# An adaLN block of attention and ternary feed-forward: product groups in four parts over pairs of steps, four exponential tiles, bias columns loaded first, a wider feed-forward order

**Profile.** One profiled execution on the slowest core, in us unless ns is written; L12 is line 12 of the kernel. 1 busy time (PEld: TensorE's weight loads), 2 busy tenths in 40 slices (PEclk: granted clock), 3 DMA queues, 4 the chain that ended last, 5 costly groups with the idle time before them and its releaser, 6 DMA issues.

```text
span 789.7 us, 11792 instructions; the slowest of 8 cores (780.6 to 789.7 us)
## 1 busy us (share of the span) xinstructions
PE 626.7 (79%) x3073; PEld 273.5 (35%) x3073; DVE 381.7 (48%) x760; ACT 398.3 (50%) x468; POOL 93.1 (12%) x192
## 2 busy tenths in 40 slices
PE   2973479889779797598789988899788788767965
PEld 2951234444333232233333332333233233222322
DVE  2121434654675487456522455556224553332486
ACT  1210352323566245254587665566767888666142
POOL 4500211111223102010100110000000000000020
PEclk9997789999888999699999998999999999898987
DMA  8999658655577651144402311315100012010102
GB/s 256 309 169 245 129 156 183 172 168 143 139 200 242 116 130 22 56 76 114 100 8 24 47 33 35 106 33 122 36 8 3 8 61 88 7 36 32 54 26 81
DMA packets 39580, 78.45 MB, mean 99 GB/s; under 512 B 14527, under 2 KB 20575, under 8 KB 38112
## 3 DMA queue, kind: packets, MB, share of 16 engines
q0 software_dynamic: 13056, 39.87, 23.7%
q1 hardware_dynamic: 26464, 37.84, 16.3%
HBM read 82.22 MB, written 10.02 MB: 117 GB/s over the span
## 4 chain that ended last, share of the span: by engine, by line
PE 54%; ACT 13%; DVE 11%; issue 10%; DMA 7%; SPq 4%; POOL 0%; DVEq 0%; ACTq 0%; POOLq 0%
PE p_o L637 13%; ACT sP L1058 9%; PE p_f L564 8%; PE p_s L616 8%; PE p_f L575 7%; PE p_f L695 6%; PE p_f L651 5%; DMA sx_first<-x 3%; SPq L1241 3%; DMA wma<-wma 2%; PE p_f L587 2%; DVE sam L961 2%; ACT ssum L1071 1%; PE p_o L543 1%; DMA sden<-ssum 1%
## 5 line engine op out<-in xcount | busy, mean ns | idle before, releaser
L1058 ACT ACTIVATE sP<-p_s 128x1024 bf16<-128x1024 f32 (+1 forms) x320 | 275.0, 895 | 233.2 <-PE p_s L616 208.8
L637 PE MATMUL p_o<-sP,sV 128*65 128x512 bf16 (+3 forms) x640 | 153.3, 363 | 10.4 <-DVE sP L896 5.1
L616 PE MATMUL p_s<-sQ,sK 64*128 64x512 bf16 (+3 forms) x640 | 102.6, 364 | 48.9 <-ACT sP L1058 35.5
L896 DVE TENSOR_TENSOR sP<-sP,sE 128x480 bf16<-128x480 bf16 (+2 forms) x152 | 52.6, 360 | 115.8 <-ACT sP L1058 114.5
L564 PE MATMUL p_f<-hT,wqk_s 128*128 128x512 bf16 x368 | 86.5, 382 | 4.8 <-DVE sK L792 4.3
L637 PEld LDWEIGHTS p_o<-sP,sV 128*65 128x65 bf16 x640 | 58.5, 113 | 90.2 <-issue 66.2
L575 PE MATMUL p_f<-wv_s,hT 128*128 128x512 bf16 x240 | 64.1, 419 | 16.0 <-ACT hT L1091 13.3
L616 PEld LDWEIGHTS p_s<-sQ,sK 64*128 64x128 bf16 x640 | 26.8, 94 | 133.1 <-issue 131.8
L695 PE MATMUL p_f<-wf_s,qT 128*128 128x512 bf16 x208 | 56.5, 421 | 16.7 <-DVE qT L986 16.7
L651 PE MATMUL p_f<-wo_s,sQ 128*128 128x512 bf16 x213 | 52.1, 389 | 0.0
L564 PEld LDWEIGHTS p_f<-hT,wqk_s 128*128 128x128 bf16 x368 | 35.1, 98 | 47.9 <-issue 9.7
(11 more groups left out here) (127 smaller groups left out, 621.1 us busy)
## 6 DMA issues: line engine op xcount, KB each, us to landing
wmb<-wmb POOLq DMA_DIRECT2D x32, 512.0 KB, 8.7
wqk_s<-wqk POOLq DMA_DIRECT2D x40, 256.0 KB, 5.3
wma<-wma POOLq DMA_DIRECT2D x8, 1024.0 KB, 22.7
x<-x SPq DMA_DIRECT2D x15, 512.0 KB, 3.6
out<-x SPq DMA_DIRECT2D x15, 512.0 KB, 2.6
sx<-x SPq DMA_DIRECT2D x11, 512.0 KB, 5.5
wst<-wo SPq DMA_DIRECT2D x8, 512.0 KB, 8.4
srb<-drec SPq DMA_DIRECT2D x31, 128.0 KB
```

The source lines that it names most:

```text
L616: m = e.matmul(p_s[s % 2][:, 512 * hb + qoff:512 * (hb + 1)], sK[o:o + 64, kt // 4, d, 128 * (kt % 4):128 * (kt % 4 + 1)], sQ[qc % 2][o:o ...
L637: m = e.matmul(p_o[0:65, 512 * hb + qoff:512 * (hb + 1)], sV[:, kt, 2 * d + hb, :], sP[:, s % 3, hb, qoff:512], start=(kt == 0), stop=(kt ...
L896: e.tensor_mul(sP[:, s % 3, :, lo:lo + width], sP[:, s % 3, :, lo:lo + width], sE[:, 2 * d:2 * d + 2, skip:skip + width]).then_inc(v_p, 1)
L1058: e.activation(sP[:, s % 3, :, qoff:512], p_s[s % 2][:].rearrange("p (h j) -> p h j", h=2)[:, :, qoff:512], AF.Exp, bias=EXPB, scale=F1).t ...
```

**Starting point.**

| what | value |
|---|---|
| time, median of 3 runs (range) | 792.27 us (788.77 to 828.47) |
| the profiled execution, its own time | 791.28 us |
| its span, slowest core (all cores) | 789.7 us (780.6 to 789.7) |
| PE busy | 626.7 us, 79% of the span |
| ACT busy, DVE busy | 398.3 us (50%), 381.7 us (48%) |
| mean granted PE clock | 0.928 |
| chain that ended last, by engine | PE 54%, ACT 13%, DVE 11%, issue 10%, DMA 7% |

**Reference program.**

```python
mod = silu(c) @ wmod                         # six rows of 1024: sa, ca, ga, sb, cb, gb
ga, gb = sign(ga) * max(|ga|, 0.25), sign(gb) * max(|gb|, 0.25)      # sign(0) is 1
h = layernorm(x) * (1 + ca) + sa
q, k, v = h @ Wq.T + bq, h @ Wk.T + bk, h @ Wv.T + bv
sim = q k^T + bias[bucket(i - j)] * SCALE    # causal; the bucket is constant for i - j >= 113
x = x + ga * ((softmax(sim) @ v) @ Wo.T + bo)
h = layernorm(x) * (1 + cb) + sb
h = clip(round(h * 127 / rowmax|h|), -128, 127) * rowmax|h| / 127
x = x + gb * (h @ w_ternary.T * scale + bias)
```

**Change tried.** Groups (K, Q, V, O, F, MG, WB) that lie between the steps are cut into four parts of two products (`_parts`); `_spread` deals the parts over pairs of steps, stage 0 included, with a first pair of a head pair weighted 1.0, 1.5, 2.0 and 2.0 in the four stages. Tiles 4 and 5 of the input are normed behind the first exponentials and no longer ahead of them. The outputs of V and T1 follow their group at once on their engine. The order inside `_feed_forward` puts more work between the links of a tile. `sP` has four places, `ssum` sits on partition 64, `cAr` shares its room. The columns `sbkc` and `sbqc` are loaded at the very start of SP's queue. `values`, `rows`, `bias_row`, `projected` and `ternary` take `first, end` as `keys_or_queries` does; `projected` waits for the scaled attention output ahead of its first product.

```diff
...
 
     t = 4 * qc
     b = [list(x) for x in between]
-    return [("O", t, 0), ("O", t, 1), *b[0],
-            ("O", t + 1, 0), ("Z2", t), ("O", t + 1, 1), *b[1], ("H2", t),
-            ("O", t + 2, 0), ("Z2", t + 1), ("QZ", t), ("O", t + 2, 1), *b[2], ("H2", t + 1), ("B", t),
-            ("T2", t), ("Z2", t + 2), ("F", t, 0), ("QZ", t + 1), ("F", t, 1), ("H2", t + 2), ("B", t + 1), *b[3],
-            ("T2", t + 1), ("F", t + 1, 0), ("QZ", t + 2), ("F", t + 1, 1), ("B", t + 2), *b[4],
-            ("O", t + 3, 0), ("O", t + 3, 1), *b[5],
-            ("T2", t + 2), ("Z2", t + 3), ("F", t + 2, 0), ("F", t + 2, 1), ("H2", t + 3),
-            *b[6], ("QZ", t + 3), ("B", t + 3), *b[7], ("T2", t + 3), ("F", t + 3, 0), ("F", t + 3, 1)]
+    return [("O", t, 0), ("O", t, 1), *b[0], ("O", t + 1, 0), ("Z2", t), ("O", t + 1, 1), ("H2", t),
+            ("O", t + 2, 0), ("Z2", t + 1), ("QZ", t), ("O", t + 2, 1), ("H2", t + 1), ("B", t), *b[1],
+            ("T2", t), ("QZ", t + 1), ("Z2", t + 2), *b[2], ("H2", t + 2), ("B", t + 1),
+            ("T2", t + 1), ("F", t, 0), ("F", t, 1), ("QZ", t + 2), ("T2", t + 2), ("B", t + 2),
+            ("F", t + 1, 0), ("F", t + 1, 1), *b[3], ("O", t + 3, 0), ("O", t + 3, 1),
+            ("F", t + 2, 0), ("Z2", t + 3), ("F", t + 2, 1), ("H2", t + 3), *b[4], ("QZ", t + 3), *b[5],
+            ("T2", t + 3), ("B", t + 3), *b[6], ("F", t + 3, 0), ("F", t + 3, 1)]
 
 
 def _last_feed_forward(t):
...
     return [("V", t, 0), ("V", t, 1)]
 
 
-COST = {"T1": 0.7, "K": 1.74, "Q": 1.74, "V": 1.74, "O": 1.74, "F": 1.74, "T2": 0.7, "MG": 2.0, "WB": 1.74}
-
-
-def _spread(seq, slots, first_weight):
-
-
-    hold = MULTIPLY[STEPS[slots[0]][0]]
+COST = {"T1": 0.6, "T2": 0.6}
+PARTS = 4
+
+
+def _parts(seq):
+
+    out = []
+    for item in seq:
+        if item[0] in COST:
+            out.append((item, COST[item[0]]))
+        elif item[0] in PSUM_KINDS:
+            out += [(("part", item, i), 0.435) for i in range(PARTS)]
+        else:
+            out.append((item, 0.0))
+    return out
+
+
+def _spread(seq, qc, first_weight):
+
+
+    slots = [s for s, step in enumerate(STEPS) if step[0] == qc and s % 2 == 0]
     weight = [first_weight if STEPS[s][2] == 0 else 1.0 for s in slots]
-    total = sum(COST.get(i[0], 0.0) for i in seq)
+    todo = _parts(seq)
+    total = sum(cost for _, cost in todo)
     out = {s: [] for s in slots}
-    todo = list(seq)
     done, upto = 0.0, 0.0
-    for i, (s, wt) in enumerate(zip(slots, weight)):
+    for s, wt in zip(slots, weight):
         upto += wt * total / sum(weight)
-        while todo and not (todo[0][0] == "O" and i <= hold) and done < upto - 0.5 * COST.get(todo[0][0], 0.0):
-            done += COST.get(todo[0][0], 0.0)
-            out[s].append(todo.pop(0))
-    out[slots[-1]] += todo
+        while todo and done < upto - 0.5 * todo[0][1]:
+            item, cost = todo[0]
+            if item[0] == "part" and item[1][0] == "O" and s - slots[0] <= MULTIPLY[qc]:
+                break
+            done += cost
+            out[s].append(todo.pop(0)[0])
+    out[slots[-1]] += [item for item, _ in todo]
     return out
 
 
...
 
     before = [("L1", 0), ("L1", 1), ("Z1", 0), ("Z1", 1), ("M1", 0), ("M1", 1), ("M1", 2), ("M1", 3)] + _project(0)
     before += [("M1", 4), ("M1", 5), ("T1", 1, 0), ("T1", 1, 1), ("M1", 6), ("M1", 7)]
-    before += [("K", 0, 0), ("Q", 0, 0), ("L1", 4), ("L1", 5)] + [("V", t, 0) for t in range(4)]
-    before += [("Z1", 4), ("Z1", 5)]
-    slots = [[s for s, step in enumerate(STEPS) if step[0] == qc] for qc in range(NQC)]
-
...
+    before += [("K", 0, 0), ("Q", 0, 0)] + [("V", t, 0) for t in range(4)]
+
+    k0, q0, k1, q1, k2, q2, k3, q3 = ([(which, qc, d) for d in range(NP)] for qc in range(NQC) for which in "KQ")
+    v = [("V", t, half) for t in range(NT) for half in (0, 1)]
+    mg = [("MG", g) for g in range(8)]
+    seq = [k0[1], q0[1], ("L1", 4), ("L1", 5), ("Z1", 4), ("Z1", 5), k0[2], q0[2], v[1]] + _project(2)
+    seq += [k0[3], q0[3], v[3]] + _project(3) + [v[5], k0[4], q0[4], mg[0], v[7], k1[0], q1[0], k0[5], q0[5]]
+    seq += [k1[1], q1[1], mg[1], k1[2], q1[2], k0[6], q0[6], v[8], v[9], k1[3], q1[3], mg[2], k0[7], q0[7], v[10]]
+    seq += [k1[4], q1[4], v[11], mg[3], v[12], k1[5], q1[5], v[13], k1[6], q1[6], v[14], mg[4], k1[7], q1[7], v[15]]
+    fill = _spread(seq, 0, 1.0)
     wof = [("WOF", c) for c in range(NCH)]
-    seq = _project(4) + [("PK", 4)] + _values(8) + [("PK", 5), ("MG", 5), wof[0]] + _values(9) + [wof[1], ("PK", 6)]
-    seq += _project(5) + [wof[2], ("PK", 7), ("V", 10, 0), ("MG", 6), wof[3], ("V", 10, 1), ("BO",),
-                          ("V", 11, 0), wof[4], ("V", 11, 1), ("MG", 7), wof[5], k2[0], k2[1], wof[6], k2[2], wof[7]]
-    seq += [k2[3], ("WB", 0), ("PK", 0), ("WB", 1), ("PK", 1), ("FB",), ("X2", 0), ("X2", 1), ("X2", 2), k2[4],
-            ("PK", 2), k2[5], ("PK", 3), k2[6], ("ON",)]
-    seq += _feed_forward(0, [[k2[7]], [], [], [], [], q2[0:2], q2[2:4], q2[4:5]]) + q2[5:]
-    fill |= _spread(seq, slots[1], 2.5)
-    k3 = [("K", 3, d) for d in range(NP)]
-    q3 = [("Q", 3, d) for d in range(NP)]
-
-    seq = _project(6) + _values(12) + _project(7) + _values(13) + _values(14) + _values(15) + k3[:4]
-    seq += _feed_forward(1, [[k3[4]], [k3[5]], [], [k3[6]], [k3[7]], q3[0:1], q3[1:2], q3[2:3]]) + q3[3:4]
-    fill |= _spread(seq, slots[2], 3.0)
-    seq = q3[4:6] + _feed_forward(2, [q3[6:7], [], q3[7:8], [], [], [], [], []])
-    fill |= _spread(seq, slots[3], 8.0)
+    seq = _project(4) + [("PK", 4), v[16], v[17], ("PK", 5), mg[5], wof[0], v[18], wof[1], v[19], ("PK", 6)]
+    seq += _project(5) + [wof[2], ("PK", 7), v[20], mg[6], wof[3], v[21], ("BO",), wof[4], v[22], wof[5], v[23],
+                          mg[7], wof[6], k2[0], wof[7], k2[1], ("PK", 0), k2[2], ("PK", 1)]
+    seq += [("WB", 0), ("PK", 2), ("WB", 1), ("FB",), ("X2", 0), ("X2", 1), ("X2", 2), k2[3], ("PK", 3), ("ON",)]
+    seq += _feed_forward(0, [[k2[4]], [k2[5]], [k2[6]], [k2[7]], q2[0:2], q2[2:4], q2[4:5]]) + q2[5:]
+    fill |= _spread(seq, 1, 1.5)
+
+    seq = _project(6) + v[24:26] + _project(7) + v[26:32] + k3[:1]
+    seq += _feed_forward(1, [[], [k3[1]], [k3[2]], [k3[3]], [q3[0]], [q3[1]], [q3[2]]])
+    fill |= _spread(seq, 2, 2.0)
+    seq = [q3[3], k3[4], q3[4], k3[5], q3[5]] + _feed_forward(2, [[k3[6]], [q3[6]], [q3[7]], [k3[7]], [], [], []])
+    fill |= _spread(seq, 3, 2.0)
     after = _last_feed_forward(12)
     return before, fill, after
 
...
                 loads.append(("X2", NT - 1))
 
 
...
     late = []
     later = {}
     order += [("QK", 0), ("QK", 1)]
-    for s, (qc, d, kt) in enumerate(STEPS):
-
-        if s % 2 == 0:
-            order += [("EX", s), ("EM", s)]
-            if kt == 0 and s:
-                order += [("SU", s - 1), ("NM", s - 1)]
-                later.setdefault(s + INVERT[qc], []).append(("NR", s - 1))
-                later.setdefault(s + INVERT[qc] + 2, []).append(("NB", s - 1))
-                later.setdefault(s + MULTIPLY[qc], []).append(("NX", s - 1))
-            order += [("EX", s + 1), ("EM", s + 1)]
-        for item in late:
-            if item[0] == "Z1":
-                order.append(item)
-            else:
-                put_out(item)
-        late = []
-        order += later.pop(s, [])
-        order += blocks + loads
+    for s in range(0, len(STEPS), 2):
+
+        qc, _, kt = STEPS[s]
+        order += [("EX", s), ("EM", s)]
+        if kt == 0 and s:
+            order += [("SU", s - 1), ("NM", s - 1)]
+            later.setdefault(s + INVERT[qc], []).append(("NR", s - 1))
+            later.setdefault(s + INVERT[qc] + 2, []).append(("NB", s - 1))
+            later.setdefault(s + MULTIPLY[qc], []).append(("NX", s - 1))
+        order += [("EX", s + 1), ("EM", s + 1)]
+        order += late + later.pop(s, []) + later.pop(s + 1, []) + blocks + loads
+        late.clear()
         blocks.clear()
         loads.clear()
         for item in FILL[s]:
...
                 late.append(item)
                 continue
             order.append(item)
-            if item[0] in "KQ" and item[1] > 0:
-                blocks.append(("LD", *item))
-            if item[0] == "V" or item[0] == "T1" and item[2] == 1:
-                late.append(item)
+            if item[0] == "part" and item[2] == PARTS - 1:
+                put_out(item[1])
+                if item[1][0] in "KQ" and item[1][1] > 0:
+                    blocks.append(("LD", *item[1]))
             elif item[0] in PSUM_KINDS:
                 put_out(item)
-        if s % 2:
-            order += [("QK", i) for i in (s + 1, s + 2) if i < len(STEPS)] + [("PV", s - 1), ("PV", s)]
-    for item in late:
-        put_out(item)
+        order += [("QK", i) for i in (s + 2, s + 3) if i < len(STEPS)] + [("PV", s), ("PV", s + 1)]
     for s in sorted(later):
         order += later[s]
     order += blocks + loads
...
         wf, at_wf = sb("wf_s", [128, NCH, D], BF16)
```

(191 more changed lines are left out.)

12 lines of the change are left out of this document (1 added, 11 removed).

**Forecast.** The prediction took PE to bound the kernel, busy for 626.7 of 789.7 us. Gains of 10 + 17 + 14 + 7 = 48 us, taken as 38 us for new waits, gave 754 us, range 734 to 777.

**Effect.** Change in run time: -1.4%.

The changed kernel takes 782.98 us, median of 4 runs, against 793.05 us for 4 runs of the kernel before: ratio 0.9863, 95% interval 0.9814 to 0.9912. It is faster by 1.4%, 10 to 11 us, where 754 us was forecast. (The ratio leaves out executions in which one die ran at a lower clock, as in the slowest run of each kernel, 827 us after and 828 us before.)

A forecast was written before the change was run, and what follows sets the result against it.

The forecast's parts named there:

- The start: At the kernel's start, loading bias columns first and moving two tiles' norms behind the first exponentials gains 10 us.
- The attention: In the attention, even fill wins back half of PE's 35.5 us of waits for exponentials, 17 us.
- The feed-forward: In the feed-forward, wider spacing wins back 14 us of PE's waits for transposed integers (16.7 us) and integers (7.7 us).
- The clock: On PE, fewer long gaps give back perhaps four groups of eight at 3.57 instead of 1.73 us, 7 us.
- The allowance: On ACT, output copies ahead of the next exponentials bring new waits, so 38 us is taken from 48 us.
- the way to the other side: Early-stage transfers, held `p_f` banks and feed-forward links leave only some 10 us at the start: 782 us; within 2%, 0.13.

**Why the prediction was wrong: the late stages gained, and stage 0 lost more to transfers than was set aside.**

The forecast was 754 us, from a sum of gains of 48 us less 10 us for new waits. Measured were 783 us, 10 to 11 us less than before. The range ended at 777 us and missed.

**The main cause.** Stage 0 of the attention, the first 32 of its 320 steps, became 35.3 us longer (158.1 us against 122.8), although it began 21.1 us sooner. The largest part that was isolated is the order of SyncE's transfers: 2 MB of weights were issued 3 to 7 us ahead of a 4 KB transfer of softmax sums, where it had been 13 to 14 us. The 4 KB took 21.0 us, DVE waited 13.8 us for them, the drains of both `p_f` banks (the two banks through which all work between the attention steps goes) stood behind that in DVE's order, and PE was idle for 14.6 us. With these three weight transfers issued later and nothing else changed, the sums landed in 8.0 us, the next steps began 15 us sooner and the kernel took 771.3 us (ratio to before 0.9716, against 0.9863 for the change). That is 12 of the 29 us between forecast and measurement, and enough to bring the time into the range. The rest is spread over the terms below, and a part of it stays open: with the weights moved, the lead over the old kernel still fell from 9.5 us at step 12 to 1.4 us at step 32.

The Trainium skill, "DMA: Bandwidth & Descriptors", section "Queues, rings and completion order", says that SyncE owns one row of rings on the 16 engines and that each ring's descriptors are consumed in order; the 21.0 and 8.0 us agree with small sums queued behind bulk weights. They don't show that the order alone does it: GpSimd's 512 KB transfers of row weights, on a queue of their own, took 13.7 us at the median from 95 to 165 us, where they had taken 7.8 us, so the engines as a whole were also fuller.

**The start, 10 us from early bias columns and later norms.** The step failed in its cause. It read that PE waited 11.8 us for the first queries and that DVE waited for the bias column, and didn't ask what else the first steps need. They need the bias table, which landed at 84 us, and DVE now waited 28.3 us for it. The first exponential came 21.1 us sooner, but that of step 4 only 7.7 us. With the columns loaded at their old place the kernel took 785.4 us, the same within the noise as with them first. The start of step 8 is 12 us earlier than before, but it is so with the columns in either place, so it came from the rest of the change (the norms behind the first exponentials and the new deal); which of these wasn't told apart. With the columns first and the table's wait taken out of the first eight steps, step 8 came another 9 us sooner and step 12 only 1 us: the second part of the table keeps SyncE waiting for 24 us, and input tiles and sums are issued behind it.

**The attention, 17 us back from waits for exponentials.** Right: they fell by 18.3 us, from 35.5 to 17.2. With whole groups dealt over the same pairs they were 29.6 us and the ratio to before was 0.9998 against 0.9863 with parts, about 11 us. Half of the cores had a lower granted clock in that run, but on the others, too, stages 2 and 3 took as long, 346.0 us together at the median of all cores against 325.1 with parts and 348.3 before. So the parts carry nearly all of what the late stages won. The price that the step did not have: the parts lengthened stage 0 by 9.4 us against whole groups. The stall behind the sums is in both, so it is not the parts that made it; most of the 9.4 us lies between steps 16 and 24, and why was not isolated.

**The feed-forward, 14 us back.** The mechanism was right for one of its two waits, and little of it reached the time. The wait for transposed integers fell from 16.7 to 3.5 us, but that for the integers themselves rose from 7.7 to 10.9 us: 10 us less together. Most of this lies in stage 1, which took 169.9 us against 170.8. A new wait of DVE for output weights, 8.9 us on the slowest core, held PE for 8.5 us there; what else took the gain was not told apart. Against the old order in this same kernel the gain is larger: with the old order of the feed-forward put back alone, the kernel took 800.0 us, 17 us more (ratio 1.0085 against 0.9863), and the wait for the transposed integers was 30.9 us.

**The clock, 7 us back.** Nothing: the mean granted clock is 0.931 over the cores, 0.932 before. The longest gap of PE for transposed integers fell from 7.3 to 2.1 us, but gaps of 18.6 and 14.6 us came in stage 0, and the stretch at a low clock moved rather than went: on the slowest core 0.79 from 120 to 160 us, where it had been 1.00, and 0.87 from 80 to 120 us, where it had been 0.79. A group of eight right behind a gap took 3.57 us against 1.73 us, in both kernels. With the weights issued later the mean granted clock was 0.940. The Trainium skill, "TensorE: Matmul & The Clock Gate", section "Part 1: The HAM clock gate (the "warmup" mystery)", gives levels of 1.2 and 2.4 GHz; the two durations of a group agree with that ratio.

**The allowance, and the way to the other side.** This is the term that was mis-sized most. Ten us were set aside for new waits, put on ACT's output copies. Stage 0 alone grew by 35 us, and its two longest new waits were DVE's, for transfers. The sentence on the other side named transfers in the early stage and 782 us. That the time came out there is in part luck: it expected the start's 10 us to be all that remained, and the start was lost while stages 2 and 3 gained 23 us. Transfers did hold the early stage, but the links of the feed-forward waited less than before and not as long as it said.

**What to carry to other kernels.**

When a change lets the first step start sooner, list everything that step and the next few read, with the time at which each lands; the latest of them bounds the gain. Here the bias table landed at 84 us, just when the first exponential used to begin. In a kernel whose engines all follow one list, shifting compute also shifts transfers against each other: look for small transfers on the critical path that now follow bulk ones on the same queue, and for in-order engines on which a drain stands behind a wait for them. And read a gain stage by stage: the finer parts won 21 us in the late stages and cost 9 us in stage 0, and waits that went in stage 1 left it as long as it was.

**What the runs showed of the hardware that was not expected.**

- A 4 KB transfer took 21.0 us behind 2 MB issued 3 to 7 us earlier on the same issuing engine (16.1 to 27.0 us over the eight cores), and 8.0 us with these out of the way (5.1 to 8.2). The bulk slowed as well: the two 512 KB transfers took 19.2 us at the median where they had taken 8.0 us, with row weights and key/query blocks under way at the same time.
- Writing the first 384 KB of the bias table to DRAM took 40.95 us from 30 us on, while GpSimd's queue of weight transfers took 94% of the DMA engines' time (30 to 72 us). The second part, 1152 KB, took 24.9 us from 73 us on, in the run without the table's wait in the first eight steps.
